# Decay factors kept in PSUM through the drain, and gate biases folded into the input weights

## What was changed

The decay factors stay in banks 1 and 7 in the drain too, with the waits of the main iterations. So the sums over the states move from banks 0 and 7 to banks 0 and 6, and C is spread into bank 5 alone. The layer-normed input of the LSTM sums to zero over its 128 channels, so its first channel can be dropped: the first row of the input weights is subtracted from the others (a matmul with `less_first`), the sum of the two bias vectors takes its place (a matmul with `first_row`), and the first channel of the input is set to one. The bias matmul and the biases of the two activations go. The output gate has banks of its own, and its semaphore.

```diff
         bw_total = carve(1)
 
         fin_all = ring[:, 0:N]
-        da_drain = [[xh[:, (4 + HV * i + h) * CH:(5 + HV * i + h) * CH] for h in range(HV)] for i in range(2)]
-        y_bank = [bank[0], bank[7]]
+        y_bank = [bank[0], bank[6]]
         ident = xh[:, CH:CH + P]
         c_sb = [xh[:, (2 + i) * CH:(3 + i) * CH] for i in range(2)]
         b_bank = [bank[3], bank[4]]
         c_bank = [bank[5], bank[6]]
-        gates = [[bank[0], bank[1]], [bank[2], bank[3]]]
+        cell_gates = [[bank[0], bank[1]], [bank[2], bank[3]]]
+        out_gate = [[bank[4], bank[7]], [bank[5], bank[6]]]
...
+            if isinstance(k, int) and k - 3 >= DIRECT:
+                eng.wait_ge(xl_ready, k - 2)
+                ops.memset(xls[0:1, k - 3, :], 1.0).then_inc(xl_one, 1)
...
+            def fold_bias():
+                pe.wait_ge(mixed_copied, NC)
+                pe.wait_ge(fold_ready, 6)
+                pe.wait_ge(bias_loaded, 16)
+                nc.tensor.matmul(mixed[:, :], less_first[:, :], W("w_ih"), start=True, stop=False)
+                nc.tensor.matmul(mixed[:, :], first_row[:, :], bias_rows[:, :], start=False, stop=True).then_inc(folded, 1)
+
             def step(k, par, adj, pre, scan, post):
+                if isinstance(k, int) and k == NC:
+                    fold_bias()
...
                 def spread_c(n):
-                    if drains(k) and (cs > NC - 2 or n >= 2):
-                        pe.wait_ge(c_copied, hc_count(cs, n - 2, True))
+                    if drains(k) and (cs > NC - 2 or n >= 1):
+                        pe.wait_ge(c_copied, hc_count(cs, n - 1, True))
                     elif n >= 2 and n - 2 in POOL_HC:
                         pe.wait_ge(c_copied, hc_count(cs, n - 2, True))
                     else:
                         wait_hc(pe, cs, n - 2)
-                    spread(c_bank, c_ready, DS + n, n)
+                    spread(c_bank, c_ready, DS + n, 0 if drains(k) else n)
...
                     if n == 0:
-                        pe.wait_ge(mixed_copied, NC)
+                        pe.wait_ge(w_ih_ready, 1)
...
 
-            pe.wait_ge(bias_ready, 1)
             pe.wait_ge(lstm_init, 2)
+            pe.wait_ge(w_ih_ready, 1)
             pe.wait_ge(xls_in, 16)
+            pe.wait_ge(xl_one, 1)
...
+            def gate_out(tau_par, b, q):
+                if q == 3:
+                    return out_gate[b][tau_par][:, 0:HS]
+                return cell_gates[b][tau_par][:, q * HS:(q + 1) * HS]
+
             def input_part(t, tau_par, b, alone=False):
 
-                g = gates[b][tau_par]
-                nc.tensor.matmul(g[:, 0:BG * HS], bias_w[:, :], bias_cols, start=True, stop=False, skip_group_check=True)
                 for q in range(4):
-                    last = nc.tensor.matmul(g[:, q * HS:(q + 1) * HS], W("w_ih", q * D, (q + 1) * D),
-                                     xls[:, b * (NC // 2):(b + 1) * (NC // 2), bass.ds(t * SPC, SPC)],
-                                     start=False, stop=alone and q == 3, skip_group_check=True)
+                    last = nc.tensor.matmul(gate_out(tau_par, b, q), W("w_ih", q * D, (q + 1) * D),
+                                            xls[:, b * (NC // 2):(b + 1) * (NC // 2), bass.ds(t * SPC, SPC)],
+                                            start=(q in (0, 3)), stop=alone and q in (2, 3), skip_group_check=True)
+                    if alone and q == 2:
+                        last.then_inc(gates_ready, 1)
                 if alone:
-                    last.then_inc(gates_ready, 1)
+                    last.then_inc(out_gate_ready, 1)
 
             def hidden_part(t, tau_par, b, done):
-                g = gates[b][tau_par]
                 wait(pe, hid_ready, done)
                 for q in range(4):
-                    last = nc.tensor.matmul(g[:, q * HS:(q + 1) * HS], W("w_hh", q * D, (q + 1) * D),
+                    last = nc.tensor.matmul(gate_out(tau_par, b, q), W("w_hh", q * D, (q + 1) * D),
                                             hs[:, t, b * HS:(b + 1) * HS],
-                                            start=False, stop=(q == 3), skip_group_check=True)
-                last.then_inc(gates_ready, 1)
+                                            start=False, stop=(q in (2, 3)), skip_group_check=True)
+                    if q == 2:
+                        last.then_inc(gates_ready, 1)
+                last.then_inc(out_gate_ready, 1)
...
 
                 for b in range(2):
                     if from_zero and b == 1:
-                        pe.wait_ge(xl_ready, NC)
+                        pe.wait_ge(xl_one, 1 + NC - DIRECT)
                     input_part(begin, 0, b, from_zero)
                 two_steps(begin, done, True, False, from_zero)
...
-            act.dma_start(bias_in[0:4, :], lstm_bias).then_inc(bias_loaded, 16)
-            act.dma_start(bias_in[32:36, :], lstm_bias).then_inc(bias_loaded, 16)
-            act.dma_start(bias_in[64:68, :], lstm_bias).then_inc(bias_loaded, 16)
+            act.dma_start(bias_rows[:, :], lstm_bias).then_inc(bias_loaded, 16)
...
-                    nc.scalar.activation(dest, c_bank[n % 2][:, :], ACT.Copy).then_inc(c_copied, 1)
+                    nc.scalar.activation(dest, c_bank[0 if drains(k) else n % 2][:, :], ACT.Copy).then_inc(c_copied, 1)
...
+                    if isinstance(k, int) and k == NC and s == 0:
+                        act.wait_ge(folded, 1)
+                        nc.scalar.activation(W("w_ih"), mixed[:, :], ACT.Copy).then_inc(w_ih_ready, 1)
                     if scan:
                         if s == 0:
                             act.wait_ge(dt_ready, cs + 1)
                         for h in range(HV):
 
-                            if drains(k):
-                                act.wait_ge(scan_done, HV * DS * cs + (HV * (s - 2) + h + 1))
-                            else:
-                                wait(act, scan_done, HV * DS * cs + (HV * (s - 1) + h + 1))
-                            nc.scalar.activation(da_drain[s % 2][h] if drains(k) else da[h], dt[par][:, h, :], ACT.Exp,
+                            wait(act, scan_done, HV * DS * cs + (HV * (s - 1) + h + 1))
+                            nc.scalar.activation(da[h], dt[par][:, h, :], ACT.Exp,
                                                  scale=a_neg[:, h * DS + s:h * DS + s + 1]).then_inc(da_ready, 1)
                         if s > 0:
                             save_state(cs, s - 1)
...
-            act.wait_ge(bias_ready, 2)
...
-                            g = gates[b][e]
+                            g = cell_gates[b][e]
                             act.wait_ge(gates_ready, done)
-                            nc.scalar.activation(tg_c_half[:, b, 0, :], g[:, 2 * HS:3 * HS], ACT.Tanh, bias=go_bias[:, 0:1])
+                            nc.scalar.activation(tg_c_half[:, b, 0, :], g[:, 2 * HS:3 * HS], ACT.Tanh)
 
                             nc.scalar.activation(sg[b][:, 0:2 * HS], g[:, 0:2 * HS], ACT.Sigmoid).then_inc(sg_ready, 1)
-                            nc.scalar.activation(sg[b][:, 2 * HS:3 * HS], g[:, 3 * HS:4 * HS], ACT.Sigmoid,
-                                                 bias=go_bias[:, 1:2])
+                            act.wait_ge(out_gate_ready, done)
+                            nc.scalar.activation(sg[b][:, 2 * HS:3 * HS], out_gate[b][e][:, 0:HS], ACT.Sigmoid)
                             act.wait_ge(cell_ready, done)
...
+            nc.gpsimd.memset(first_row[:, :], 0.0).then_inc(fold_ready, 1)
+            nc.gpsimd.memset(less_first[:, :], 0.0).then_inc(fold_ready, 1)
+            pool.wait_ge(fold_ready, 2)
+            nc.gpsimd.memset(first_row[:, 0:1], 1.0).then_inc(fold_ready, 1)
+            nc.gpsimd.affine_select(out=less_first[:, :], in_=less_first[:, :], compare_op=ALU.not_equal, fill=1.0, base=0,
+                                    pattern=[[-1, P]], channel_multiplier=1).then_inc(fold_ready, 1)
+            pool.wait_ge(fold_ready, 4)
+            nc.gpsimd.memset(less_first[0:1, :], -1.0).then_inc(fold_ready, 1)
+            pool.wait_ge(fold_ready, 5)
+            nc.gpsimd.memset(less_first[:, 0:1], 0.0).then_inc(fold_ready, 1)
...
+                if isinstance(k, int) and k == NC + 1:
+                    pool.wait_ge(xls_in, 16)
+                    nc.gpsimd.memset(xls[0:1, 0:DIRECT, :], 1.0).then_inc(xl_one, 1)
...
-            nc.vector.memset(bias_w[:, :], 0.0).then_inc(bias_ready, 1)
-            dve.wait_ge(bias_loaded, 48)
...
-            for i in range(2):
-                nc.vector.tensor_tensor(out=go_bias[:, i:i + 1], in0=V("go_ih", i), in1=V("go_hh", i), op=ALU.add)
-            full, tail = bias_in[:, 0:P], bias_in[:, P:2 * P]
-            for i in range(PARTS):
-                r = slice(32 * i, 32 * i + 4)
-                link(nc.vector.tensor_tensor(out=full[r], in0=full[r], in1=tail[r], op=ALU.add))
-                link(nc.vector.tensor_copy(bias_mid[r, :], full[r]))
```

(33 more changed lines are left out.)

## What the kernel has to compute

```python
# x: 8192 x 128, adj: 8192 x 8192, all float32
def gnn(x):                                   # 1: graph convolution, layer norm, Mamba block
    h = relu(adj @ x @ gcn_w + gcn_b)
    h = layernorm(h) * ln_g + ln_b
    xc, z = split(h @ w_in)                   # 256 channels each
    u = silu(conv4(xc) + conv_b)
    dt, B, C = ...                            # dt = softplus(...), B and C 8192 x 16
    dA = exp(dt[:, :, None] * A)              # decay factors, 256 channels x 16 states
    dBu = dt[:, :, None] * B[:, None, :] * u[:, :, None]
    hst = dA_t * hst + dBu_t                  # scan over the 8192 rows; y_t = hst @ C_t
    return ((y + u * D_skip) * silu(z)) @ w_out

def lstm(xl):                                 # 2: over the 8192 rows, hidden size 128
    gates = xl @ W_ih.T + b_ih + b_hh + h @ W_hh.T
    i, f, g, o = split(gates)
    c = sigmoid(f) * c + sigmoid(i) * tanh(g)
    h = sigmoid(o) * tanh(c)

x = x + gnn(layernorm(x))
out = x + gated_sums(lstm(layernorm(x)))      # 2 h + prefix and suffix sums of selected h
```

## Where the time went without the edit

| what | value |
|---|---|
| the measured time, median of 3 | 1773.65 us |
| the profiled execution: its own time, its span | 1775.21 us, 1773.4 us |
| busy over the span: PE, DVE, ACT, POOL | 1593.0, 1508.7, 1046.8, 1027.3 us |
| main iterations, 100 to 1250 us: PE, DVE, ACT, POOL busy of 1150 | 1107.05, 1078.54, 742.05, 889.78 us |
| drain, 1250 to 1330 us: the same, of 80; PE clock | 48.51, 73.14, 46.42, 46.24 us; 0.85 |
| drain, 1330 to 1400 us: the same, of 70; PE clock | 42.55, 69.03, 30.61, 35.05 us; 0.80 |
| drain, 1400 to 1440 us: the same, of 40; PE clock | 25.58, 36.49, 13.86, 18.86 us; 0.87 |
| LSTM, 1600 to 1700 us: the same, of 100; PE clock | 98.91, 53.26, 63.66, 0.00 us; 1.00 |

### Its profile

One profiled execution on the slowest core, in us unless ns is written; L12 is line 12 of the kernel. 1 busy time (PEld: TensorE's weight loads), 2 busy tenths in 40 slices (PEclk: granted clock), 3 DMA queues, 4 the chain that ended last, 5 costly groups with the idle time before them and its releaser, 6 DMA issues. The chain is left out here.

```text
span 1773.4 us, 21077 instructions
## 1 busy us (share of the span) xinstructions
PE 1593.0 (90%) x5362; PEld 801.5 (45%) x5362; DVE 1508.7 (85%) x1636; ACT 1046.8 (59%) x2092; POOL 1027.3 (58%) x446
## 2 busy tenths in 40 slices
PE   6999999999999999999999999999565679999963
PEld 2444344444344444434344444434222249989940
DVE  8418999999999999999999999999989955545579
ACT  3245676757666675757666675757554446656643
POOL 3034878778888877878887877878754520000012
PEclk9999999999999999999999999999888889999975
DMA  8976665666566575666566576665002020000002
GB/s 318 333 258 233 220 216 208 234 232 222 206 218 243 169 270 214 216 231 222 219 202 247 180 260 227 211 235 181 12 0 89 6 93 8 0 1 0 0 0 95
DMA packets 52093, 298.32 MB, mean 168 GB/s; under 512 B 5532, under 2 KB 5544, under 8 KB 19112
## 3 DMA queue, kind: packets, MB, share of 16 engines
q1 hardware_dynamic: 49680, 293.30, 46.7%
q10 hardware_dynamic: 2328, 4.21, 0.6%
HBM read 285.69 MB, written 11.80 MB: 168 GB/s over the span
## 5 line engine op out<-in xcount | busy, mean ns | idle before, releaser
L493 PE MATMUL bank<-ring,xh 128*128 128x512 f32 x2048 | 955.7, 595 | 14.1 <-DVE xh L943 13.6
L858 POOL TENSOR_TENSOR work<-work 128x1024 f32<-128x1024 f32 x210 | 517.1, 2463 | 238.8 <-DVE work L1054 232.5
L493 PEld LDWEIGHTS bank<-ring,xh 128*128 128x128 f32 x2048 | 389.1, 191 | 458.5 <-issue 424.0
L1093 DVE TENSOR_TENSOR_SCAN work<-bank,hstate,work 128x512 f32<-128x512 f32 x448 | 548.9, 1265 | 1.3
L733 ACT ACTIVATE bank<-work,a_neg 128x512 f32<-128x512 f32 x448 | 302.1, 688 | 264.8 <-DVE work L1093 264.5
L1046 DVE TENSOR_TENSOR work<-work,bank 128x1024 f32<-128x1024 f32 x256 | 309.5, 1214 | 52.7 <-PE bank L430 39.1
L430 PE MATMUL bank<-bc_parts,sel 96*128 96x512 bf16 x512 | 192.9, 388 | 27.1 <-DVE work L1054 25.8
L1054 DVE TENSOR_TENSOR work<-work,bank 128x1024 f32<-128x1024 f32 x182 | 216.2, 1194 | 0.0
L425 PE MATMUL bank<-work,w_sb 128*128 128x512 f32 (+2 forms) x352 | 184.4, 621 | 27.5 <-ACT work L649 10.3
L908 POOL TENSOR_TENSOR ring<-work,ring 128x512 f32 (+1 forms) x16 | 17.8, 1113 | 307.3 <-DVE ring L1204 305.4
L821 POOL TENSOR_TENSOR work<-work 128x1024 f32<-128x1024 f32 x48 | 116.0, 2417 | 79.7 <-ACT work L631 79.6
(11 more groups left out here) (138 smaller groups left out, 1571.2 us busy)
## 6 DMA issues: line engine op xcount, KB each, us to landing
ring<-adj_t SPq DMA_DIRECT2D x256, 1024.0 KB, 4.9
xh<-x_rows SPq DMA_DIRECT2D x16, 256.0 KB, 6.7
work<-x_t SPq DMA_DIRECT2D x16, 256.0 KB, 4.7
x_scratch<-work ACTq DMA_DIRECT2D x16, 256.0 KB, 5.5
work<-x_scratch SPq DMA_DIRECT2D x1, 4096.0 KB, 13.7
out_t<-ring SPq DMA_DIRECT2D x16, 256.0 KB, 2.3
xl_scratch<-work SPq DMA_DIRECT2D x13, 256.0 KB, 2.2
ring<-xl_scratch SPq DMA_DIRECT2D x1, 3328.0 KB, 12.0
```

What stands on the lines that cost most here:

```text
L493: last = nc.tensor.matmul(mixed[:, :], xn[:, j, :], a, start=(j == 0), stop=(j == BLK - 1))
L858: nc.gpsimd.tensor_tensor(out=acc, in0=hc[0] if n == 1 else acc, in1=hc[n % 2], op=ALU.add).then_inc(y_added, 1)
L1093: nc.vector.tensor_tensor_scan(hb[s % 2][:, h, :], da_drain[s % 2][h] if drains(k) else da[h], dbu[s % 2][:, h, :], hstate[:, HV * s + h:H ...
```

## Measured

The kernel now needs 2.5% less time.

| | before | after |
|---|---|---|
| the measured time, median of 4 | 1773.84 us | 1729.77 us (1729.56 to 1731.43) |
| the ratio | 1 | 0.9754, 95% interval 0.9737 to 0.9771 |
| the profiled execution's span | 1773.4 us | 1729.6 us |

What follows compares the result with a forecast made beforehand. The prediction took VectorE to bound the drain and TensorE the LSTM. From 1773.6 us it took 22 us net in the drain and 14 us in the LSTM, for 1737 us, range 1722 to 1752 us.

Steps and rivals of the forecast that it cites:

- 22 us less in the drain: Drain: 39 us of excess scan time goes, less 14 us and a few more given back, 22 us net.
- 14 us less in the LSTM: LSTM, bound by TensorE: 128 bias weight load slots, estimated at 0.11 us each, go and give 14 us.
- The main cause, as forecast: Drain: scans with decay factors in SBUF seem to wait behind GpSimd's products; mean 1875 ns against 1265 ns.
- what would be given back: Drain: 14 us for new waits and TensorE's sums, a few more for the fold and write of ones.
- 39 us of excess scan time: Drain: 64 scans at a mean of 1875 ns against 1265 ns carry 39 us, expected to go.
- 14 us for new waits: Drain: given back for ScalarE answering within a step, TensorE's sums beside a shorter VectorE step, and one C bank.
- a few more for the fold of the biases into the weights and the write of ones into the LSTM's input: Drain: a few us given back for the fold at its start and GpSimd's write of ones into 13 chunks.
- The two tiles, named first: Drain: two decay tiles in place of four make ScalarE answer within a step; its softplus work stands in the first iteration.
- TensorE's sums: Drain: four sums a state, 754 ns each, are 3.0 us beside a VectorE step shrinking to about 3.7 us.
- the separate gate would shorten the loop: LSTM: the separate output gate shortens the 3.42 us recurrent loop further; TensorE stays the bound at 3.56 us.
- The way to a slower kernel: Drain: tight waits leave TensorE waiting at a low clock, loss exceeds both gains, 1779 us; slower by over 0.2% 0.03.

## Review

### Why the prediction was right, and where it was off

The forecast was 1737 us, 22 us less in the drain and 14 us less in the LSTM. The kernel went from 1773.8 to 1729.8 us, 44 us less: by the traces 29.6 us in and around the drain and 14.2 us in the LSTM.

**The main cause, as forecast: the scans of the drain (the last iterations, in which the adjacency is used up) stood behind GpSimd, because both of their wide operands lay in SBUF.** With the decay factors alone put back in SBUF the kernel took 1760.9 us, so their place is worth 31 of the 44 us. The 64 scans of the drain took 1875 ns on average from SBUF before and take 1.27 us from PSUM. That GpSimd is the other party is shown, not only that the place matters: with the factors in SBUF and GpSimd's products cut to 32 of 512 columns the median scan took 1274 ns, against 1850 ns with the full products. In the kernel with the factors in SBUF a pair of scans issued 1.11 us into a GpSimd product of 2.35 us takes 3.50 us: it ends two scans after GpSimd does, less some 0.2 us. Beside such a product, with the factors in PSUM, it takes 2.45 us. The Trainium skill, SBUF — State Buffer, section "Who interferes with whom", says that a VectorE instruction with two SBUF inputs contends with a GpSimd instruction that reads SBUF, that one with at most one SBUF input (outside the 2-port modes) does not, and that the shared ports are an exclusive lock. This case's traces agree: 3.50 against 2.45 us.

**The gross size was right, and what would be given back was sized too large.** The forecast took 39 us of excess scan time; VectorE's busy time in the drain fell by 39.5 us. It then gave back 14 us for new waits and a few more for the fold of the biases into the weights and the write of ones into the LSTM's input, for 22 us net. Measured: VectorE's idle time in the drain rose by 10.3 us (8.96 to 19.27), the drain began 1.0 us later, and the short stretch behind it became 1.4 us shorter, for 29.6 us net. That is the term that was mis-sized: some 17 us forecast, 9.9 us measured. It makes 7.6 of the 7.8 us by which the spans fell further (43.8 us) than the sum of 36 us.

**The causes named for the give-back were weighed wrongly.** Of the 10.3 us of new idle time, 5.1 us are there even with four decay tiles in SBUF, two C banks and GpSimd's products cut short (14.1 against 9.0 us idle before): the scans are shorter and cover less of TensorE's work. One C bank in place of two adds 2.7 us in the drain, by one run of each, and perhaps 1 us to the kernel; with slow scans the kernel with one took 1760.9 us and that with two 1762.8. The last 2.5 us come with two decay tiles and GpSimd's full products together. The two tiles, named first, can't be charged with the one wait of a scan for ScalarE (1.2 us), as it is there with four tiles too (1.1 us). The forecast also named TensorE's sums. The spread of B does stand behind four of them: in one wait of VectorE they took 1.88 us at a clock of 1.00, in another 3.62 us at 0.52. What they cost in all isn't shown: with half of them left out in 14 of 16 states the idle time was still 17.0 us, but the granted clock fell from 0.86 to 0.71 and a sum matmul rose from 690 to 899 ns.

**The LSTM, as forecast.** TensorE is its bound, a half step fell from 1.89 to 1.785 us, and the stretch of the LSTM from 251.2 to 237.1 us: 14.2 us against 14 forecast. The 128 bias matmuls are what TensorE lost. The separate output gate has no part in the gain: with it put back into the bank of the other gates, with one signal for all, the kernel took 1731.0 us with the same half step, though its recurrent loop was 3.32 us and not 3.11. Nor have the two activations that lost their biases (0.37 to 0.28 us each), since they lie in that loop, which had time to spare before as well (3.42 us against two half steps of 1.89). The forecast said that the separate gate would shorten the loop but TensorE would stay the bound, and that is so. With the LSTM part of the change alone the kernel took 1762.8 us, 7 to 13 us under before by its interval. Its trace has the LSTM stretch at 237.5 us, the drain 1.4 us longer than before and the stretch behind the drain 3.1 us shorter; what the fold and the ones do in either isn't shown.

**The way to a slower kernel did not come.** It had the tight waits of the drain leave TensorE at a low clock and the loss exceed both gains. The granted clock in the drain rose a little instead, from 0.84 to 0.86.

### What to carry to other kernels

When VectorE and GpSimd run side by side, look at the shortest and the median duration of one instruction in one form: 1250 ns at the least and 1675 at the median is a sign that it waits inside itself, and no list of waits shows it. Here moving one of its two SBUF operands to PSUM took it out of GpSimd's way. VectorE was the bound, and of the 39.5 us that its work fell the drain got 29.2 us shorter; the rest showed up as waits for the next engine. In the LSTM, where TensorE issued back to back, the instructions taken from it counted (128 bias matmuls, 14 us); a shorter latency beside it (0.21 us a step) was worth nothing, as the loop was not the bound.

### What the runs showed of the hardware that was not expected

Taking matmuls away from TensorE did not relieve it in proportion. With half of the sums over the states left out in most steps of the drain, 54 matmul records fewer (162 against 216), its granted clock went from 0.86 to 0.71, the bf16 spreads from 413 to 488 ns and the sums from 690 to 899 ns, so that its busy time fell by only 7% (105.45 to 97.83 us) for a quarter of the records less, and the kernel took 1730.8 us against 1729.8. The Trainium skill, TensorE: Matmul & The Clock Gate, section "Part 1: The HAM clock gate (the "warmup" mystery)", says that the clock is set by how busy TensorE has been of late; the trace agrees in direction, 0.86 to 0.71.

Whether a GpSimd instruction that only writes SBUF holds up a scan with two SBUF inputs is open. Within the recorded span of a GpSimd memset of 5.6 us, a pair of scans took 3.50 us in the kernel with the full products (from 1358.76 us) and 2.45 us in the one with the short products (from 1345.09 us), and the profile's spans for GpSimd are rough.
